# Attention with the q, k and v biases as matmul terms, shared evictions of q and k, and v evicted by ScalarE

## The edit

The biases of q, k and v become one more matmul term each: bias rows of 8 (q, k; picked by a 0/1 column) or 2 partitions (v), prepared once at the start on VectorE and TensorE. The high parts of q and k are then one ScalarE eviction, the low parts one VectorE subtraction, and the stacking takes 5 DMAs in place of 6. v leaves PSUM by a ScalarE copy instead of a VectorE addition. The clamp of the softmax sum goes away (a tiny bias is added as z is copied out), and the two multiplications by its reciprocal are one. `v_pos` shares its buffer with `xres`.

```diff
 N_LOGITS = TOKENS * E
-STACK_DMAS = 6
+STACK_DMAS = 5
+INF = float("inf")
 def wait(eng, sem, value):
...
     beta = sb("beta", [P, TB, D])
-    bv = sb("bv", [P, TB, D])
-    bq = sb("bq", [P, KC])
-    bk = sb("bk", [P, KC])
+    b_qk = sb("b_qk", [P, 2, KC])
+    b_parts = sb("b_parts", [P, 2, 2, KC], F32R)
+    qk_bias = sb("qk_bias", [4 * KC, P], F32R)
+    v_bias = sb("v_bias", [2, D], F32R)
+    pick = sb("pick", [4 * KC, 2 * KC], F32R)
+    one = sb("one", [2, 1], F32R)
+    tiny = sb("tiny", [P, 1])
     ctx_raw = sb("ctx_raw", [P, KC, S])
...
     xT_lo = sb("xT_lo", [P, KC, S], F32R)
-    q_hi, q_lo, k_hi, k_lo = (sb(n, [P, S], F32R) for n in ("q_hi", "q_lo", "k_hi", "k_lo"))
-    q_stk = [sb(f"q_stk{h}", [P, UH, S], F32R) for h in range(2)]
-    k_stk = [sb(f"k_stk{h}", [P, UH, S], F32R) for h in range(2)]
+    qk_hi, qk_lo = (sb(n, [P, 2, S], F32R) for n in ("qk_hi", "qk_lo"))
+    qk_stk = [sb(f"qk_stk{h}", [P, UH, 2, S], F32R) for h in range(2)]
     v_raw = sb("v_raw", [P, TB, D])
-    v_pos = sb("v_pos", [P, TB, D])
+    v_pos = xres
     v = sb("v", [P, TB, HEADS, VP])
...
     zT = sb("zT", [P, 2, S])
-    z_sum = sb("z_sum", [P, TB, UH])
     z_inv = sb("z_inv", [P, TB, UH])
...
         sp.dma_start(gate_raw[:, :, 0:E], io["gateT"]).then_inc(w_loaded, 16)
-        for name, dst in (("gamma", gamma), ("beta", beta), ("bv", bv), ("bq", bq), ("bk", bk)):
+        for i, name in enumerate(("bq", "bk")):
+            sp.dma_start(b_qk[:, i, :], io[name]).then_inc(b_loaded, 16)
+        sp.dma_start(u[0:2, 0, :], io["bv"][0:2, 0, :]).then_inc(b_loaded, 16)
+        for name, dst in (("gamma", gamma), ("beta", beta)):
             sp.dma_start(dst[:], io[name]).then_inc(b_loaded, 16)
...
             wait(sp, s_full, head(n - 1, h, UH))
-            for dst, row, src in ((q_stk, 0, q_hi), (k_stk, 0, k_hi), (q_stk, 1, q_hi), (k_stk, 1, k_lo), (q_stk, 2, q_lo), (k_stk, 2, k_hi)):
-                sp.dma_start(dst[h][row * DH:(row + 1) * DH, :, :].bitcast(F32),
-                             src[:].bitcast(F32)).then_inc(stacked[h], 16)
+            sp.dma_start(qk_stk[h][0:DH, :, :, :].bitcast(F32), qk_hi[:].bitcast(F32)).then_inc(stacked[h], 16)
+            for row, i, src in ((1, 0, qk_hi), (1, 1, qk_lo), (2, 0, qk_lo), (2, 1, qk_hi)):
+                sp.dma_start(qk_stk[h][row * DH:(row + 1) * DH, :, i, :].bitcast(F32),
+                             src[:, i, :].bitcast(F32)).then_inc(stacked[h], 16)
...
         for h in range(2):
-            pool.memset(q_stk[h][:].bitcast(F32), 0.0)
-            pool.memset(k_stk[h][:].bitcast(F32), 0.0)
+            pool.memset(qk_stk[h][:].bitcast(F32), 0.0)
+        pool.memset(one[:].bitcast(F32), 1.0)
         pool.memset(v[:, :, :, DH + 1:VP], 0.0)
...
                 alone(pool, pool_passed)
-                pool.tensor_scalar(v_raw[:], v_raw[:], 0.0, None, ALU.min).then_inc(v_pos_done, 1)
+                pool.tensor_scalar(v_raw[:], v_raw[:], 0.0, -INF, ALU.min, ALU.max).then_inc(v_pos_done, 1)
             if live(2):
...
     def _(act):
-        act.wait_ge(b_loaded, 16 * 5)
+        act.wait_ge(tiny_set, 2)
         def normalise(dst, src, norm, done):
...
             wait(act, stacked[1 - h], 16 * STACK_DMAS * (n + h))
-            act.activation(q_hi[:], turn[:, 0, :], ACT.Identity, bias=bq[:, h:h + 1])
-            act.activation(k_hi[:], turn[:, 1, :], ACT.Identity, bias=bk[:, h:h + 1]).then_inc(qk_hi_ready, 1)
+            act.activation(qk_hi[:], turn, ACT.Copy).then_inc(qk_hi_ready, 1)
+
+        def keep_v(n):
+            wait(act, v_full, n + 1)
+            wait(act, v_ready, n)
+            act.activation(v_raw[:], turn, ACT.Copy).then_inc(v_raw_ready, 1)
         def copy_z(b, h):
...
             wait(act, z_full, 2 * b + h)
-            act.activation(zT[:], pv, ACT.Copy).then_inc(zT_ready, 1)
+            act.activation(zT[:], pv, ACT.Identity, bias=tiny[:, 0:1]).then_inc(zT_ready, 1)
         def residual(p):
             wait(act, t_ready, p)
+            wait(act, v_ready, cap(p + 2, B))
             alone(act, act_passed)
...
                         copy_z(p, 1)
+                    if at == (1, 0) and live(1):
+                        keep_v(n)
                     if at == (0, 3) and live(1):
...
         last.then_inc(w_split, 1)
+        dve.tensor_reduce(tiny[:], ident[:].rearrange("p (a v) -> p a v", v=VP)[:, :, DH], AX_X, ALU.max).then_inc(tiny_set, 1)
         dve.wait_ge(b_loaded, 16 * 5)
+        split = {side: b_parts[:, side, :, :] for side in (0, 1)}
+        v_hi, v_lo, v_low = u[0:2, 1, :], xhat2[0:2, 0, :], xhat2[0:2, 1, :]
+        dve.tensor_copy(split[0], b_qk[:])
+        dve.tensor_copy(v_hi.bitcast(F32R), u[0:2, 0, :])
+        dve.tensor_tensor(pick[:], ident[0:4 * KC, 0:2 * KC], ident[0:4 * KC, 2 * KC:4 * KC], ALU.add).then_inc(bias_split, 1)
+        dve.wait_ge(tiny_set, 1)
+        dve.tensor_scalar(tiny[:], tiny[:], 1e-30, None, ALU.mult).then_inc(tiny_set, 1)
+        dve.wait_ge(bias_split, 1)
+        dve.tensor_tensor(split[1], b_qk[:], split[0].bitcast(F32), ALU.subtract).then_inc(b_parts_set, 1)
+        dve.tensor_tensor(v_lo.bitcast(F32R), u[0:2, 0, :], v_hi, ALU.subtract).then_inc(bias_split, 1)
+        dve.wait_ge(bias_split, 2)
+        dve.tensor_scalar(v_low, v_lo, ident[0:2, 1:2], None, ALU.mult).then_inc(bias_split, 1)
+        dve.wait_ge(bias_split, 3)
+        dve.scalar_tensor_tensor(v_bias[:], v_hi, ident[0:2, 0:1], v_low, ALU.mult, ALU.add)
+        dve.wait_ge(bias_turned, 1)
+        dve.tensor_copy(qk_bias[:], back[0:4 * KC, 0, 0:P]).then_inc(bias_set, 1)
         dve.wait_ge(const_set, 1)
...
             wait(dve, qk_hi_ready, 2 * n + h + 1)
-            dve.scalar_tensor_tensor(q_lo[:], turn[:, 0, :], bq[:, h:h + 1], q_hi[:].bitcast(F32), ALU.add, ALU.subtract)
-            dve.scalar_tensor_tensor(k_lo[:], turn[:, 1, :], bk[:, h:h + 1], k_hi[:].bitcast(F32), ALU.add, ALU.subtract)\
-               .then_inc(qk_lo_ready, 1)
+            dve.tensor_tensor(qk_lo[:], turn, qk_hi[:].bitcast(F32), ALU.subtract).then_inc(qk_lo_ready, 1)
         def norm_z(b, h):
...
             zz = back.rearrange("p c (h v) -> p c h v", v=VP)
-            dve.tensor_scalar(z_sum[:], zz[:, :, :, DH], 1e-30, None, ALU.max).then_inc(z_sum_done, 1)
-            wait(dve, z_sum_done, unit + 1)
-            dve.reciprocal(z_inv[:], z_sum[:]).then_inc(z_inv_done, 1)
+            dve.reciprocal(z_inv[:], zz[:, :, :, DH]).then_inc(z_inv_done, 1)
             wait(dve, z_inv_done, unit + 1)
             wait(dve, z_stored[h], 16 * b)
-            for c in range(TB):
-                last = dve.tensor_tensor(z[h][:, :, c, :], zz[:, c, :, 0:DH], z_inv[:, c, :].unsqueeze(2).to_broadcast([P, UH, DH]), ALU.mult)
-            last.then_inc(z_ready, 1)
+            dve.tensor_tensor(z[h][:].rearrange("p h c d -> p c h d"), zz[:, :, :, 0:DH],
+                              z_inv[:].unsqueeze(3).to_broadcast([P, TB, UH, DH]), ALU.mult).then_inc(z_ready, 1)
         def statistics(b, norm, src):
...
                         qk_low(n, 0)
-                    if (h, j) == (1, 0) and live(1):
-                        wait(dve, v_full, n + 1)
-                        wait(dve, v_ready, n)
-                        dve.tensor_tensor(v_raw[:], turn, bv[:], ALU.add).then_inc(v_raw_ready, 1)
                     if (h, j) == (1, 1) and live(-3):
...
         pe.wait_ge(const_set, 1)
-
-        def three(out, terms):
-
-            flat = [(a[i], m[j]) for a, m in terms for i, j in ((0, 0), (0, 1), (1, 0))]
+        pe.wait_ge(b_parts_set, 1)
+        pe.transpose(back[0:4 * KC, 0, 0:P], b_parts[:].bitcast(F32).rearrange("p s i c -> p (s i c)"), ident[:]).then_inc(bias_turned, 1)
+        pe.wait_ge(bias_set, 1)
+
+        def three(out, terms, bias_term=()):
+
+            flat = [(a[i], m[j]) for a, m in terms for i, j in ((0, 0), (0, 1), (1, 0))] + list(bias_term)
             for i, (a, m) in enumerate(flat):
...
             half = slice(h * P, (h + 1) * P)
-            three(turn[:, 0, :], [((w_hi["q"][:, c, half], w_lo["q"][:, c, half]), (xT_hi[:, c, :], xT_lo[:, c, :])) for c in range(KC)])
-            three(turn[:, 1, :], [((w_hi["k"][:, c, half], w_lo["k"][:, c, half]), (ctx_hi[:, c, :], ctx_lo[:, c, :])) for c in range(KC)])\
-                .then_inc(qk_full, 1)
+            three(turn[:, 0, :], [((w_hi["q"][:, c, half], w_lo["q"][:, c, half]), (xT_hi[:, c, :], xT_lo[:, c, :])) for c in range(KC)],
+                  [(qk_bias[:], pick[:, h:h + 1].to_broadcast([4 * KC, S]))])
+            three(turn[:, 1, :], [((w_hi["k"][:, c, half], w_lo["k"][:, c, half]), (ctx_hi[:, c, :], ctx_lo[:, c, :])) for c in range(KC)],
+                  [(qk_bias[:], pick[:, KC + h:KC + h + 1].to_broadcast([4 * KC, S]))]).then_inc(qk_full, 1)
         def values(n):
...
                 tok = slice(i * P, (i + 1) * P)
```

(11 more changed lines are left out.)

## What the kernel has to compute

```python
q = decoded @ Wq.T + bq          # decoded = layernorm(x), x is (16, 256, 256)
k = encoded @ Wk.T + bk          # encoded = ctx_1024
v = encoded @ Wv.T + bv
# split into 16 heads of 16
qk = jnp.einsum('bhqd,bhkd->bhqk', q, k)
attn = softmax(qk, axis=-1)
v = jnp.where(jnp.isnan(v), 0.0, v)
z = jnp.einsum('bhqk,bhkd->bhqd', attn, v)
x = z + decoded
return layernorm(x) * gamma + beta
```

## Baseline

| what | value |
|---|---|
| median of 3 runs | 2025.99 us (2025.23 to 2027.46) |
| profiled execution, own time | 2026.18 us |
| profiled execution, span | 2024.4 us |
| busy over the span | TensorE 93%, VectorE 59%, ScalarE 34%, GpSimd 18% |
| 200 to 240 us (attention), busy | TensorE 32.93, VectorE 37.93, ScalarE 25.09, GpSimd 15.57 us of 40 |
| granted TensorE clock, slices of 40 us from 40 to 520 us | 0.89 to 1.00 |
| DMA share, 200 to 240 us | 0.67 |

### Its profile

The page is one execution under the profiler, slowest core; times in us unless marked ns, Lnnn a source line. Parts: engine busy times, 40 slices in busy tenths (PEclk is TensorE's granted clock), DMA queues, the critical chain, the costliest instruction groups (busy, mean ns, idle before and its releaser), DMA issues.

```text
span 2024.4 us, 37243 instructions
## 1 busy us (share of the span) xinstructions
PE 1876.3 (93%) x12842; PEld 1662.5 (82%) x12842; DVE 1188.9 (59%) x2494; ACT 688.0 (34%) x1317; POOL 359.6 (18%) x625
## 2 busy tenths in 40 slices
PE   3888788888489999999999999999999999999998
PEld 3777666667378899999999999999999999999998
DVE  3989899899467664544444444444444444444444
ACT  2667667666332222222222222222222222222222
POOL 4344444434300031100110111011001101100000
PEclk9999999999689999999999999999999999999999
DMA  4665665565100020010001001000100100000000
GB/s 90 86 92 82 90 88 81 86 88 68 58 4 0 1 84 1 0 41 1 0 0 42 1 0 42 1 1 0 42 1 0 42 1 1 0 0 12 21 21 32
DMA packets 80583, 65.80 MB, mean 33 GB/s; under 512 B 38664, under 2 KB 75632, under 8 KB 78448
## 3 DMA queue, kind: packets, MB, share of 16 engines
q1 hardware_dynamic: 80496, 64.66, 17.3%
HBM read 30.98 MB, written 8.39 MB: 19 GB/s over the span
## 4 chain that ended last, share of the span: by engine, by line
PE 70%; DVE 1%; ACT 0%; issue 0%; DVEq 0%; ACTq 0%
PE psum L1000 35%; PE psum L987 35%; DVE stage L943 0%; ACT h_raw L823 0%; PE psum L1027 0%; DVE h_hi L889 0%; PE psum L1047 0%; DVE h_lo L891 0%; DVE w_lo L863 0%; ACT w_hi L815 0%; DVE x L899 0%; PE psum L1037 0%; DVE bit L937 0%; DVE tried L939 0%; DVE accept L933 0%
## 5 line engine op out<-in xcount | busy, mean ns | idle before, releaser
L823 ACT ACTIVATE h_raw<-psum,b 128x512 f32<-128x512 f32 x512 | 351.9, 687 | 1084.7 <-PE psum L987 1082.4
L889 DVE CAST h_hi<-h_raw 128x512 fp32r<-128x512 f32 x512 | 223.8, 437 | 692.3 <-ACT h_raw L823 689.0
L1000 PE MATMUL psum<-w_hi,h_hi 128*128 128x256 f32 x2048 | 575.7, 281 | 1.6 <-DVE h_lo L891 1.5
L1000 PE MATMUL psum<-w_hi,h_lo 128*128 128x256 f32 x2048 | 575.0, 281 | 0.0
L1000 PE MATMUL psum<-w_lo,h_hi 128*128 128x256 f32 x2048 | 574.6, 281 | 0.0
L987 PE MATMUL psum<-x2T_hi,w_hi 128*128 (+1 forms) x1024 | 409.3, 400 | 4.9 <-DVE w_lo L863 4.9
L1000 PEld LDWEIGHTS psum<-w_lo,h_hi 128*128 128x128 f32 x2048 | 390.7, 191 | 19.1
L1000 PEld LDWEIGHTS psum<-w_hi,h_hi 128*128 128x128 f32 x2048 | 384.4, 188 | 25.6 <-DVE h_lo L891 3.2
L987 PE MATMUL psum<-x2T_lo,w_hi 128*128 (+1 forms) x1024 | 405.1, 396 | 0.0
L987 PE MATMUL psum<-x2T_hi,w_lo 128*128 (+1 forms) x1024 | 399.0, 390 | 0.0
L1000 PEld LDWEIGHTS psum<-w_hi,h_lo 128*128 128x128 f32 x2048 | 384.5, 188 | 0.0
(11 more groups left out here) (140 smaller groups left out, 1463.1 us busy)
## 6 DMA issues: line engine op xcount, KB each, us to landing
q_stk<-q_hi SPq DMA_DIRECT2D x64, 128.0 KB, 4.2
k_stk<-k_hi SPq DMA_DIRECT2D x64, 128.0 KB, 4.9
stage<-in_w1T SPq DMA_DIRECT2D x8, 1024.0 KB, 5.0
stage<-in_w2T SPq DMA_DIRECT2D x8, 1024.0 KB, 7.0
x<-in_x SPq DMA_DIRECT2D x16, 256.0 KB, 2.8
ctx_raw<-in_ctxT SPq DMA_DIRECT2D x16, 256.0 KB, 3.5
k_stk<-k_lo SPq DMA_DIRECT2D x32, 128.0 KB, 5.0
q_stk<-q_lo SPq DMA_DIRECT2D x32, 128.0 KB, 5.5
```

The source lines that it names most:

```text
L823: act.activation(h_raw[j % 2][:], h_bank[j % HB], ACT.Gelu_apprx_tanh, bias=b1_now[s][:, j:j + 1]).then_inc(gelu_done, 1)
L889: dve.tensor_copy(h_hi[j % HN][:], h_raw[j % 2][:]).then_inc(h_hi_done, 1)
L1000: last = pe.matmul(y_bank[y][:, c, :], a[j % HN][:, tok], m[s][:, j, :], start=(j == 0 and i == 0 and c % 2 == 0), stop=(j == JC - 1 and i ...
```

## Measured

Run time stayed within half a per cent, up by 0.23%.

The kernel takes 2030.56 us (median of 13 runs, 2029.64 to 2033.59) where the kernel before took 2025.99 us: a ratio of 1.0023, 95% interval [1.0015, 1.0032]. It is slower by about 4.6 us, not faster by 24. Each later ratio is to the kernel before, run again beside it (medians 2026.62 and 2026.38 us). Two executions of later kernels (5021 us with one Newton step fewer, and 3769 us with three stacking DMAs besides) took far longer than their others and stand in no median here, and the first of them is the only traced one of its kernel.

What follows compares the result with a forecast made beforehand. The prediction took VectorE to bound the attention stage: 30 us saved in 16 batches, less 5 for ScalarE's DMA wait and 1 for bias preparation, gives 24 us, so 2002 us, range 1989 to 2015.

Steps and rivals of the forecast that it cites:

- VectorE bounds the stage: Attention stage, about the first 520 us: VectorE, busy in over 90% of a 30.3 us batch, sets its time.
- the pieces: Work off VectorE per attention batch: v addition 0.68 us, low parts 0.55, clamps 0.35, multiplications 0.3; together 1.9 us.
- Six matmuls, 0.7 us, where TensorE has slack: Bias terms on TensorE in each attention batch: neighbours start 0.12 us apart, so 0.7 us, absorbed by slack.
- ScalarE's sum hardly moves: Attention batch: ScalarE gains v's copy, about 0.61 us, but evicts q and k once instead of two of 0.474 us.
- One DMA issue less ends the transfer earlier: Stacking in an attention batch: dropping one DMA issue of about 0.6 us makes the transfer end earlier.
- ScalarE's wait for this transfer would stay or grow a little: Attention: ScalarE's stacking DMA wait, 2.1 us a batch, persists or grows; 0.3 to 0.4 us given back, 5 in all.
- The start: Bias preparation at the kernel's start: a chain of small operations adds an estimated 1 us.
- The other side: Attention loop, not VectorE's sum, sets the batch: 0.4 us a batch more, near 2032 us; chance of slower 0.05.

## Review

### Why the prediction was wrong

It forecast 2002 us, and 2030.56 us were measured. Point by point:

- **"VectorE bounds the stage": the step that failed.** It was read from VectorE's busy share, over 90%, and each microsecond taken off it was counted as one of the kernel. The main cause of the outcome is this: VectorE's sum of work didn't set the length of a batch, so taking work off it gained almost nothing, and the new matmul terms made a batch longer. At full clock a batch had 27.85 us of VectorE's work in 29.7 us before, and 26.48 us in 30.1 us after. Two other kernels, both with such terms and with all their steady batches but one at full clock, say it more cleanly: the old kernel with zero terms had 27.74 us of VectorE's work in 30.2 us, the new one with v copied by VectorE had 27.00 us in 30.1 us. What sets the batch of the new kernel instead is a loop that passes from VectorE's means through GpSimd's roots to ScalarE's normalisation (7.16 us), beside ScalarE's wait for the stacking DMA. With one Newton step less on GpSimd, and nothing else changed in the new kernel, it took 2009.5 us, 21.1 us less. With two stacking DMAs left out as well it took 1995.7 us: the chain fell to 5.60 us and a batch from 30.1 to 28.5 us, at 26.3 us of VectorE's work. Leaving out those DMAs alone gave 1.8 us. In the kernel before, the same stretch took 7.12 us and ended together with ScalarE's work behind its DMA wait; that these two held that kernel's loop is read from its trace, as no run shortened them there.
- **Where the pieces went.** VectorE does belong to the loop in a part of the batch: in one at full clock before, it had no gap in the last 17.5 us ahead of the next means (218.39 to 235.85 us), so a piece saved there could count. The addition of v (0.68 us) lay elsewhere, at 207.76 us, in the stretch from the means (206.16) to the normalisation (213.28). The clamp and the merged multiplication of one half lay where ScalarE works without a pause for 7.4 us (183.6 to 191.0 us in the trace before). In the rest, it seems, the bias terms took more than VectorE gave. This placing is read from the traces; no run took the pieces one by one. The saving itself was 1.4 us a batch rather than 1.9, as neighbouring operations overlap: the two low parts of q and k had started 0.4 us apart, not 0.48.
- **"Six matmuls, 0.7 us, where TensorE has slack": the size was wrong.** Matmuls of 128 rows start 0.12 us apart, but with a term of 8 or 2 rows between them it is 0.51 us from the start ahead of it to the start behind it. That is 0.39 us a term and 2.3 us a batch, and in each of the three groups of projections two such terms stand in front of transposes that the loop needs. Padded to 128 rows with zeros, the same terms cost 0.12 us each. The Trainium skill, "TensorEngine Tiling (Array Packing)", section Key Properties, says that a change of the tiling mode drains TensorE; the trace agrees, if 8 rows count as another mode than 128. Added to the kernel before as zeros, the terms lengthened a full-clock batch from 29.7 to 30.2 us.
- **"ScalarE's sum hardly moves": true, and not the point.** Its work in a batch went from 20.14 to 20.33 us, but its queue runs in order, and the copy of v waits there 2.3 us for the projection. With v copied by VectorE at its old place the kernel took 2023.5 us, 7 us less. Batches at full clock were equally long (30.1 us), with 0.5 us more work on VectorE; the gain goes with a clock that didn't fall in steady batches, where it had fallen in every second one, which then took 31.3 us.
- **"One DMA issue less ends the transfer earlier": no.** Five DMAs move the bytes of six; from the first issue to ScalarE's next high part it was 9.1 us before and 9.3 us after, each the mean of eleven batches. That ScalarE's wait for this transfer would stay or grow a little was right: 17.5 us before, 18.2 us after, from 150 to 400 us.
- **Left out: the granted clock.** Most batches before contain a fall to the 1.2 GHz level (stage mean 0.94). More work on TensorE went with a higher clock, and less with a lower one: with the zero terms added to the kernel before it was 0.99, without any terms in the new one 0.94, against 0.97. So each of these changes seems to give part of its effect back: with the terms left out altogether the new kernel still took 2029.3 us. The Trainium skill, "TensorE: Matmul & The Clock Gate", Part 1, says the default state is the slow one and activity releases it; the trace agrees in direction.
- **The start**: 1 us was forecast. VectorE's first statistics came 1.5 us later (14.86 instead of 13.39 us), the first row maximum 2.1 us later.
- **The other side**, that the loop and not VectorE's sum sets the batch, was named with a time near 2032 us and a chance of 0.05. It deserved far more: VectorE's waits of 1.8 us a batch said already that something else released it. That its time came so close is in part luck. It counted 0.7 us for the terms, which took 2.3 us on TensorE, and no clock, which gave some of that back.

The clock's part rests on more than the traces: the mean granted clock over the span is on record for each execution, and it is 0.972 to 0.978 for the kernel before, 0.980 to 0.982 for the new one, 0.984 to 0.987 for the kernel before with zero terms, 0.969 to 0.974 for the new one without terms and 0.983 to 0.988 with v copied by VectorE. But no run set the clock by itself. How much of the 4.6 us is clock, start or the 1.7 us among the experts stays open.

### What to carry to other kernels

An engine busy for over 90% of a stage in a loop over batches may still wait for the loop. Before counting a saving, follow the batch from one start of an instruction to its next through all engines, those with little work and long dependent chains too, and ask in which stretch each saved piece lies. Here four small operations less a batch on the idlest compute engine were worth 21 us (part of it, by an estimate 7 us, through the clock), while 0.7 us a batch less on VectorE, at full clock and with the same terms, shortened a batch of 30.2 us by 0.1 us. A matmul term of few rows between matmuls of 128 took the time of three; padded with zeros it took that of one, though the padding alone left the kernel's time at 2030.0 us, as the clock fell in all steady batches. So compare batches at the same granted clock before judging.

### What was not expected of the hardware

- The 8- and 2-row terms cost 0.51 us from neighbour to neighbour; the same term with 128 rows 0.23 us (211.01 to 211.24).
- Removing TensorE's work can leave the time where it was: without the six terms a batch has 25.6 us of TensorE's work instead of 26.8, runs at a mean clock of 0.94, and takes 30.7 us, more than the 30.1 us of the batches with the terms at full clock.
- Small dependent GpSimd operations (128x6) are busy for 0.20 us each but start 0.38 us apart (207.80, 208.18, 208.57 us in the trace before).
- ScalarE's copy of z took 690 ns with a bias operand (Identity), and 597 ns as a plain copy before.
